# Delta-rule layer with experts on one core: U is copied out of PSUM by VectorE instead of ScalarE

**Profiler page.** The page is one execution under the profiler, slowest core; times in us unless marked ns, Lnnn a source line. Parts: engine busy times, 40 slices in busy tenths (PEclk is TensorE's granted clock), DMA queues, the critical chain, the costliest instruction groups (busy, mean ns, idle before and its releaser), DMA issues. The chain is left out here.

```text
span 2357.1 us, 39123 instructions
## 1 busy us (share of the span) xinstructions
PE 1821.9 (77%) x11198; PEld 1456.5 (62%) x11198; DVE 1632.7 (69%) x3803; ACT 854.2 (36%) x2353; POOL 1409.9 (60%) x1162
## 2 busy tenths in 40 slices
PE   3568988879889889889889877748698883766664
PEld 1357767767767767767667667646455552666664
DVE  3479999988998988988989999946445544222221
ACT  1234544444544544544544432242323310221221
POOL 0277877867778768768668679554000004666665
PEclk9689999999999999999999999989799986777778
DMA  6402122122122122122121220044122226666663
GB/s 196 134 19 72 37 72 72 37 74 72 37 74 72 37 65 81 37 64 68 46 68 29 63 63 1 10 156 145 56 83 80 76 78 178 165 163 157 166 168 73
DMA packets 279984, 197.00 MB, mean 84 GB/s; under 512 B 174720, under 2 KB 269056, under 8 KB 277632
## 3 DMA queue, kind: packets, MB, share of 16 engines
q1 hardware_dynamic: 258192, 164.44, 23.9%
q0 software_dynamic: 14336, 23.08, 5.4%
q10 hardware_dynamic: 7280, 7.34, 1.0%
HBM read 123.21 MB, written 71.61 MB: 83 GB/s over the span
## 5 line engine op out<-in xcount | busy, mean ns | idle before, releaser
L599 PE MATMUL sc_S<-sc_outer,ident 128*128 128x128 f32 x4096 | 589.4, 290 | 221.6 <-DVE sc_outer L925 184.6
L599 PEld LDWEIGHTS sc_S<-sc_outer,ident 128*128 128x128 f32 x4096 | 507.4, 196 | 369.3 <-issue 192.5
L824 POOL TENSOR_TENSOR sc_sqp<-sc_Sc,sc_lanes 128x1024 f32<-128x1024 f32 x256 | 518.8, 2026 | 143.9 <-ACT sc_Sc L510 141.0
L903 DVE TENSOR_REDUCE sc_DU<-sc_prod 128x32 f32<-128x544 f32 x512 | 370.4, 723 | 39.6 <-DVE sc_prod L891 37.1
L891 DVE TENSOR_TENSOR sc_prod<-sc_S,sc_lanes 128x512 f32<-128x512 f32 x512 | 351.0, 686 | 55.3 <-PE sc_S L599 33.7
L925 DVE TENSOR_TENSOR sc_outer<-sc_DU,sc_lanes 128x512 f32<-128x512 f32 x512 | 352.9, 689 | 17.1
L510 ACT COPY sc_Sc<-sc_S 128x128 f32<-128x128 f32 x512 | 191.5, 387 | 395.8 <-DVE sc_prod L891 395.5
L806 POOL TENSOR_TENSOR sc_uq<-sc_U,sc_KQ 128x256 f32<-128x256 f32 x256 | 196.7, 768 | 164.0 <-ACT sc_U L459 164.0
L606 PE MATMUL sc_OT<-ident,sc_sqp 128*128 128x128 f32 x2048 | 271.1, 277 | 0.0
L606 PEld LDWEIGHTS sc_OT<-ident,sc_sqp 128*128 128x128 f32 x2048 | 238.3, 144 | 0.0
L653 PE MATMUL sc_pj<-pj_W,pj_nT 128*128 128x512 f32 x448 | 237.4, 612 | 0.0
(11 more groups left out here) (168 smaller groups left out, 2936.0 us busy)
## 6 DMA issues: line engine op xcount, KB each, us to landing
sc_lanes<-lanes_dram SPq DMA_DIRECT2D x16, 2048.0 KB, 8.1
lanes_dram<-sc_stage SPq DMA_DIRECT2D x112, 256.0 KB, 4.1
ex_wgu<-in_L_ffn_w_gate_dram SPq DMA_DIRECT2D x64, 192.0 KB, 2.7
ex_wgu<-in_L_ffn_w_up_dram SPq DMA_DIRECT2D x64, 192.0 KB, 3.1
ex_wd<-in_L_ffn_w_down_dram SPq DMA_DIRECT2D x64, 192.0 KB, 3.9
rows_dram<-rt_rows SPq DMA_DIRECT2D x16, 640.0 KB, 3.3
scan_dram<-sc_ow SPq DMA_DIRECT2D x16, 512.0 KB, 4.3
x_again<-in_L_attn_x_dram SPq DMA_DIRECT2D x8, 1024.0 KB, 12.2
```

What stands on the lines that cost most here:

```text
L599: last = pe.matmul(S[h][:, 0:HI * HD].rearrange("p (i j) -> p i j", j=HD), m["ident"][:], outer[:, h, :, t, :], start=False, stop=t == MB ...
L824: pool.tensor_tensor(sqp[:, g, :, r].rearrange("p j (t i) -> p j t i", i=HD), Sc[:, b % RS].rearrange("p j (o i) -> p j o i", o=1) .broadc ...
L903: v.tensor_reduce(diff[b % 2][:, h], prod[:, b % 2, half[h]], AX.X, ALU.add, negate=True).then_inc(step[h], 1)
```

**Old kernel.**

| what | us |
| --- | --- |
| median of 3 runs | 2348.99 (2339.65 to 2350.67) |
| the profiled execution, own time | 2358.97 |
| its span, first to last instruction | 2357.1 |
| busy: PE / VectorE (DVE) / ScalarE (ACT) / GpSimd (POOL) | 1821.9 / 1632.7 / 854.2 / 1409.9 |
| ScalarE's copies of U (line 459), 256 of them | 54.5 busy, 213 ns each |
| first and last copy of U, from the start of the span | 132.1 and 1551.8 |

**Task.**

```python
q, k, v, beta = (heads(q), heads(k), heads(v), heads(beta))
k = k / jnp.maximum(jnp.linalg.norm(k, axis=-1, keepdims=True), NORM_EPS)
S0 = jnp.zeros((b, NH, D, D), x.dtype)          # D = 16

def step(S, inp):
    q_t, k_t, v_t, beta_t = inp
    retrieval = jnp.einsum('bhij,bhj->bhi', S, k_t)
    S = S + jnp.einsum('bhi,bhj->bhij', beta_t * (v_t - retrieval), k_t)
    o_t = jnp.einsum('bhij,bhj->bhi', S, q_t)
    return (S, o_t)
_, out_t = lax.scan(step, S0, (q, k, v, beta))
return x + out_t.transpose(1, 0, 2, 3).reshape(b, t, NH * D) @ w_out + b_out
```

**Patch.**

`copy_u` leaves ScalarE's program. VectorE does it with `tensor_copy` between the product of the first half and the sum over it, for U of the preceding block, and once more behind the last block. The wait for room in U's ring (`o_in_ready`) goes with it, and VectorE's wait for `uc_ready` ahead of the sum falls away.

```diff
--- before.py
+++ after.py
@@ -451,13 +451,6 @@
                 act.wait_ge(ss_ready, w + 2)
                 act.activation(inv[:], ss[:], ACT.Sqrt).then_inc(norm_ready, 1)
 
-            def copy_u(n, i):
-
-                act.wait_ge(outer_ready[1], n + 2)
-                if later(n, R):
-                    act.wait_ge(o_in_ready, n - R + 2)
-                act.copy(U[:, i % R], Up[i % 2]).then_inc(uc_ready, 1)
-
             def normalize_x(c, j):
 
                 if j == 0:
@@ -533,8 +526,6 @@
             def window(w, s, p, last=False, normalizes=True, turns=True, projects=True, goes_on=True):
                 for i in range(NB):
                     n = w * NB + i
-                    if i > 0 or later(n, 1):
-                        copy_u(n - 1, (i - 1) % NB)
                     copy_state(n, i)
                     if i < NB - 1:
                         put_v(s, i + 1)
@@ -583,7 +574,6 @@
             window(NWIN - 3, 1, NWIN // 2 - 2, normalizes=False, turns=False, goes_on=False)
             window(NWIN - 2, 0, NWIN // 2 - 1, turns=False, projects=False)
             window(NWIN - 1, 1, NWIN // 2 - 1, last=True, normalizes=False, turns=False, projects=False)
-            copy_u(BLOCKS - 1, NB - 1)
             for i in range(NO - 2, NO):
                 copy_turned((NWIN - 1) * NO + i)
                 evacuate(1, i, (NWIN - 1) * NO + i, NWIN // 2 - 1)
@@ -898,8 +888,6 @@
                         v.wait_ge(step[h], at)
                         if h == 0:
                             v.wait_ge(v_ready, n + 2)
-                            if later(n, 2):
-                                v.wait_ge(uc_ready, n)
                         v.tensor_reduce(diff[b % 2][:, h], prod[:, b % 2, half[h]], AX.X, ALU.add, negate=True
                                         ).then_inc(step[h], 1)
 
@@ -926,8 +914,16 @@
                                         .broadcast_to([P, HI, MB, HD]), key, ALU.mult
                                         ).then_inc(outer_ready[h], 1)
 
+                    def copy_u(n, b):
+
+                        if later(n, R):
+                            v.wait_ge(o_in_ready, n - R + 2)
+                        v.tensor_copy(U[:, b % R], Up[b % 2]).then_inc(uc_ready, 1)
+
                     at = n * STEPS
                     retrieve(0)
+                    if b > 0 or later(n, 1):
+                        copy_u(n - 1, (b - 1) % NB)
                     free(0)
                     reduce(0, at + 2)
                     retrieve(1)
@@ -953,6 +949,8 @@
                     window(p * 2 + s, s)
             window(NWIN - 2, 0)
             window(NWIN - 1, 1, last=True)
+            v.wait_ge(u_ready, BLOCKS * 2 + 1)
+            v.tensor_copy(U[:, (BLOCKS - 1) % R], Up[(BLOCKS - 1) % 2]).then_inc(uc_ready, 1)
 
 
 def attn_out(nc, m, x, scan_dram, w_out, b_out):
```

**Forecast.** The prediction took VectorE to set the scan's pace: copy priced at zero, one wait fewer giving 255 x -0.05 us = -13 us, so 2349 - 13 = 2336 us, range 2318 to 2362 us; faster by over 0.5% with 0.48.

**Outcome.** The edit saved 0.77% of the run time.

The changed kernel took 2333.55 us (median of 11 runs, 2320.28 to 2338.59) against 2350.59 us for the kernel before (11 runs, 2339.65 to 2360.30): 17 us less, ratio 0.9923, 95% interval 0.9903 to 0.9944. The profiled execution has a span of 2334.4 us, 22.7 us less than that of before; single executions of one kernel spread by more than the difference between 17 and 22.7 us.

The account below looks back on a forecast made before the run.

Parts of the forecast that it names:

- The copy costs nothing: Between VectorE's first-half product and its sum in the scan: the added 64-element copy fits idle time, priced at zero.
- The trial: Once per window a 64-element VectorE operation already stands there, lasting 0.20 us; sum starts 0.87 us after product, no later.
- Each further wait costs 0.08 us: Ahead of VectorE's sum, three waits: 0.16 us of excess gap put down to two further waits, 0.08 us each (estimate).
- -0.05 us x 255 = -13 us: Scan blocks: dropping VectorE's wait for ScalarE's copy saves 0.02 to 0.08 us per block, as the copy fills part.
- The strongest way to slower, 2426 us through GpSimd: VectorE's copy held up by GpSimd's running work, 0.4 us in 12 of 16 blocks, 77 us; slower given 0.15.
- Relief of ScalarE: ScalarE's copy of U in the scan is off the path; no gain counted for removing it.
- GpSimd gets U later, and nothing of that reaches the end: Usual scan blocks: GpSimd gets U some 0.5 us later but waits for ScalarE's Sc afterwards anyway; no effect.

**Why the prediction was right, and where it missed.**

**The main cause.** The kernel became faster because one semaphore wait left the place between a product on VectorE and the sum that depends on it, in the 192 blocks that run in a loop. There the sum started 0.82 us after the product instead of 0.89 us. With that wait alone taken out of the kernel before, and ScalarE's copies kept, the loop took 13.1 us less and the kernel 2344.1 us beside 2354.7 us (ratio 0.9958, 0.9935 to 0.9982). With the wait alone put back into the changed kernel, though its semaphore was satisfied a block earlier, the loop took 14.3 us more and the kernel 2349.7 us beside the same 2354.7 us (ratio 0.9972 against 0.9923 without the wait). The change as a whole gave 17 us, 2350.6 to 2333.6 us, and the whole scan 17.4 us in the profiled executions. Of the loop's 16.0 us, 3.5 us lie in the fifth block of each window and come from the copy's new place, and 1.7 us lie in the tenth and come from ScalarE's relief; both are shown below. The rest goes with the wait.

**"The copy costs nothing": right, but only in that place.** The prediction read this from a 64-element operation that stood in the same place once per window, in a stretch where it lasted 0.20 us and the sum came 0.87 us after the product. That stretch was one of five of the loop's twelve windows; in the other seven the operation lasted 0.76 to 0.79 us and the sum came 1.28 to 1.31 us after the product. The trial was sound for an operation that nothing holds up, which the copy proved to be. With and without the copy there, the sum starts 0.82 us after the product. Moved behind the second half's product, where the next operation is ready at once, the same copy cost 0.13 us per block, and the kernel took 2365.1 us, 0.55% slower than before. In the "VectorE: DVE Perf Modes" page of the Trainium skill, section "Rules for kernel authors", the advice for chained operations is to minimize their count and not the semaphores. By that rule this change would have been a loss, since it adds 256 operations to the busiest chain; the measurement decides otherwise here, where one operation more cost nothing and one wait less gave 13 us. With the copy behind the second product the rule holds.

**"Each further wait costs 0.08 us": nearly right in size, wrong in extent and in kind.** The prediction divided the gap by the number of waits and took it to hold in all 255 blocks. Dropping one wait gave 0.07 us, but only in the loop. The 64 blocks written out with constants have the same three waits and start the sum 0.73 us after the product; dropping a wait, or adding the copy, moves that by 0.01 us. The timeline of one block at the end of the scan would have shown it, and so would the idle time that the prediction read: 39.6 us at 0.2 us each is enough for 198 blocks, not for 255. What costs time is not the number of waits but what stands behind the one that ends last. In the loop's built program, a register instruction ahead of the sum carries the wait for the product, the wait for ScalarE's copy stood on an instruction of its own behind that, and the sum came after it (0.89 us); without that instruction it is 0.82 us. In the written-out blocks the sum itself carries the wait for the product, and the others pass before the product has ended (0.73 us). With the three waits merely reordered, so that the two long-satisfied ones pass while the product still runs, the sum in the loop started 0.72 us after the product and the kernel took 2335.8 us (ratio 0.9912, 0.9885 to 0.9939), as good as the change within the intervals, with ScalarE still copying U. It gave 21.1 of 31 us in the loop, since some blocks are limited elsewhere (the eighth of a window stayed at 5.31 us while the usual one went from 5.27 to 5.11 us), and it lost 5.8 us in the written-out blocks, where the sum started 0.10 us later: there the same order puts the wait for the product on an instruction ahead of the sum. A sentence of the "Perfetto Trace Analysis" page of the Trainium skill, section "Identifying Dependency Chains", says that an instruction waiting on several engines may have event-semaphore instructions inserted ahead of it; the built programs agree: the sum's further waits lie on an event-semaphore or a register instruction ahead of it.

**The size: -0.05 us x 255 = -13 us, measured -17 us.** The term was mis-sized twice, in opposite ways: it is 0.07 us and not 0.05 us per block, since the copy does not fill up the gap, and it counts the blocks of the loop and not all 255. 192 x 0.07 = 13.4 us comes near the 13.1 us that dropping the wait gave, but even this is partly chance. Beside the fifth, three blocks of a window gained nothing from it (the eighth, tenth and 13th), and the eleventh gained 3.0 us over the loop instead of 0.8 us. With the wait there, the eleventh block's sum started 1.23 to 1.24 us after the product in six windows; put back into the changed kernel, the wait did the same to the seventh block. Why, stays open. The near agreement of -13 us with the measured -17 us is luck in part.

**What the prediction left out: the fifth block of each window of the loop, 3.5 us, from seven of the twelve windows.** It saw that a 64-element SBUF operation of VectorE lasts 764 ns instead of 183 ns when GpSimd is at work, and used this only as a danger for the new copy. In fact the change removed this wait. Before, GpSimd's product, released by ScalarE's copy of U, began 0.03 to 0.05 us ahead of that operation in all nine cases in which it was long. With the copy on VectorE, as in the block shown above, it begins 0.17 us behind it, and the operation's median is 185 ns. The 12 blocks went from 81.0 to 77.5 us; they kept this with the dropped wait put back (78.1 us) and with ScalarE kept as busy as before (78.2 us), and did not have it with the wait dropped alone (81.2 us). The written-out parts differ by -2.5 and +1.1 us in single executions; the +1.1 us stands mainly in one block, and the rest was not followed further.

**The strongest way to slower, 2426 us through GpSimd, did not come.** The prediction feared that GpSimd's running work would hold up the copy as it does the 64-element operation in SBUF. The new copy of U lasted 211 to 217 ns in all 256 cases, and in 174 of them GpSimd was in the middle of an operation when it began. It reads PSUM. The "SBUF — State Buffer" page of the Trainium skill, section "Who interferes with whom", says that a VectorE instruction with at most one SBUF input, outside the two-port modes, does not contend with GpSimd, and that one in a two-port mode does: whoever issues first gets the shared ports for the whole instruction. The trace agrees: the copy did not vary, and the SBUF-to-SBUF operation that came 0.04 us behind GpSimd ended 0.05 us after GpSimd's. In which mode that operation ran, no run shows.

**Relief of ScalarE: priced at nothing, and worth about 2 us.** With a dummy copy and its wait put back on ScalarE (860.1 us busy instead of 810.3 us), the loop took 1066.0 us against 1065.5 us. The tenth block of a window alone lost what it had gained, 6.17 us instead of 6.04 us, 1.7 us in all; other blocks, which vary by as much between executions, hid it.

**"GpSimd gets U later, and nothing of that reaches the end": right.** In usual blocks of the loop GpSimd's product with U starts 1.8 us after VectorE's first product instead of 1.5 us (medians), and its product with the state, which follows, no later than before (2.71 against 2.77 us).

**What to carry to other kernels.**

On the engine that sets the pace, look at start-to-start times between an operation and the one that depends on it, and compare a looped block with one written out. A gap that only one of them has (here 0.89 against 0.73 us) is not the price of the dependency but of what stands behind the wait that ends last. See in the built program which instruction carries that wait: it should be the dependent operation itself. Drop waits that others imply. Here the wait for the product had to be written last in the loop and first in the written-out blocks, so the order has to be chosen for each and measured. A short operation that nothing holds up is free in such a gap and costs its slot (0.13 us here) where the next one is ready at once.

**What the runs showed of the hardware that was not expected.**

- A wait whose semaphore has had its value for a whole block still cost 0.07 us in the loop, where it stood on an instruction between the wait for the product and the sum (0.89 against 0.82 us). It cost nothing measurable in the written-out blocks, where it passed ahead of the wait for the product (0.73 us with three waits, 0.73 us with two).
- The wait that ends last cost 0.10 us more on an instruction ahead of the sum than on the sum itself (0.82 against 0.72 us in the loop, 0.83 against 0.73 us in written-out blocks). This held for values in registers and for constants alike.
- Which engine came first by 0.03 to 0.05 us decided whether a 64-element VectorE operation in SBUF took 0.18 to 0.20 us or 0.76 to 0.79 us beside GpSimd. In all nine long cases before the change GpSimd's product had begun, in all seven short ones it had not.
